# Relative-position biases through DRAM with the heads innermost and in blocks of 64 rows

**Trace summary.** One profiled execution on the slowest core, in us unless ns is written; L12 is line 12 of the kernel. 1 busy time (PEld: TensorE's weight loads), 2 busy tenths in 40 slices (PEclk: granted clock), 3 DMA queues, 4 the chain that ended last, 5 costly groups with the idle time before them and its releaser, 6 DMA issues.

```text
span 3495.9 us, 30943 instructions; the slowest of 8 cores (3481.1 to 3495.9 us)
## 1 busy us (share of the span) xinstructions
PE 1648.8 (47%) x7920; PEld 715.4 (20%) x7920; DVE 2101.4 (60%) x5165; ACT 801.4 (23%) x1266; POOL 1166.3 (33%) x1034
## 2 busy tenths in 40 slices
PE   4454454445545454454535545344554445445323
PEld 1222121212212122121212212121221212212100
DVE  1457567574666757567575656757566675756644
ACT  2232131312213131231313214131231313223000
POOL 0123333333333333333333333333333333334332
PEclk8666676666666676676666666666666666667555
DMA  9399999999999999999999999999999999999999
GB/s 174 52 178 170 181 171 170 180 168 179 169 177 174 170 179 169 182 169 167 181 169 182 169 182 170 167 183 168 182 170 179 175 170 178 168 180 171 172 169 158
DMA packets 165115, 596.29 MB, mean 171 GB/s; under 512 B 18000, under 2 KB 20176, under 8 KB 164944
## 3 DMA queue, kind: packets, MB, share of 16 engines
q0 software_dynamic: 154720, 550.57, 96.9%
q1 hardware_dynamic: 10224, 43.75, 3.6%
HBM read 1123.78 MB, written 20.97 MB: 327 GB/s over the span
## 4 chain that ended last, share of the span: by engine, by line
DMA 54%; PE 17%; issue 13%; DVE 12%; ACT 3%; POOL 2%; DVEq 0%; POOLq 0%; ACTq 0%; SPq 0%
DMA ring<-expt,fi 52%; PE psA L328 7%; PE psU L474 6%; DVE diagb L719 2%; DVE ring L709 2%; POOL ring L302 2%; PE psT L321 1%; ACT tb L502 1%; DMA wqkv<-wqkvT 1%; PE psT L409 1%; PE psA L399 1%; DVE ti L656 1%; PE psA L386 1%; DVE pk L675 1%; DVE xnb L624 1%
## 5 line engine op out<-in xcount | busy, mean ns | idle before, releaser
L709 DVE SCALAR_TENSOR_TENSOR ring<-ring,xnb 128x1024 bf16<-128x1024 bf16 x1024 | 1247.4, 1223 | 1151.0 <-DMA ring<-expt,fi 1149.3
L302 POOL DMA_INDIRECT ring<-expt,fi x1024 | 1160.4, 1133 | 2307.7 <-PE psU L474 1975.8
L474 PE MATMUL psU<-ring,diagb 128*128 128x512 bf16 x2048 | 840.3, 533 | 974.8 <-DVE diagb L719 918.2
L474 PEld LDWEIGHTS psU<-ring,diagb 128*128 128x128 bf16 x2048 | 219.2, 122 | 1253.5 <-issue 1198.2
L565 ACT ACTIVATE hg<-hd 128x4 f32<-128x4 f32 x256 | 52.6, 205 | 1438.4 <-DVE ring L709 1434.1
L719 DVE TENSOR_SCALAR diagb<-identb,hg,wall 128x128 bf16<-128x128 bf16 x1024 | 252.3, 319 | 0.5 <-ACT hg L565 0.5
L328 PE MATMUL psA<-wqkv,tb 128*128 128x512 bf16 x832 | 239.0, 441 | 14.6 <-DMA wqkv<-wqkvT 9.8
L386 PE MATMUL psA<-kring,r 64*128 64x384 bf16 x256 | 113.8, 444 | 270.3 <-DMA skr<-skd 195.8
L541 ACT ACTIVATE expb<-psA,nmax 128x384 bf16<-128x384 f32 x256 | 142.0, 579 | 238.3 <-DVE nmax L628 209.9
L565 ACT ACT_TABLE_LOAD x105 | 134.7, 1283 | 170.1 <-DVE ring L709 167.9
L321 PE MATMUL psT<-identb,nat 128*128 128x128 bf16 x800 | 70.8, 240 | 197.2 <-DVE nat L617 121.3
(11 more groups left out here) (68 smaller groups left out, 1498.7 us busy)
## 6 DMA issues: line engine op xcount, KB each, us to landing
ring<-expt,fi POOLq DMA_INDIRECT x1024
skd<-stg SPq DMA_DIRECT2D x16, 768.0 KB
skr<-skd SPq DMA_DIRECT2D x16, 768.0 KB, 11.4
xb<-xh SPq DMA_DIRECT2D x18, 512.0 KB, 15.8
out<-xb SPq DMA_DIRECT2D x16, 512.0 KB, 10.5
wqkv<-wqkvT POOLq DMA_DIRECT2D x3, 2048.0 KB, 35.6
wq<-wqT POOLq DMA_DIRECT2D x1, 4096.0 KB, 88.0
wout<-woutT POOLq DMA_DIRECT2D x1, 2048.0 KB, 59.6
```

What stands on the lines that cost most here:

```text
L302: e.indirect_dma_start(out=slot(u), out_offset=None, in_=expt[:, :], in_offset=IndirectOffsetOnAxis(ap=fi32[:, c:c + 1], axis=0),).then_in ...
L474: m = e.matmul(psU[:, 512 * half:512 * (half + 1)], diagb[:, d:d + 128], slot(i)[:, 1024 + 512 * half:1024 + 512 * (half + 1)], start=(s = ...
L709: e.scalar_tensor_tensor(out=dn, in0=dn, scalar=1.0, in1=xnb[:, D * (k % 2):D * (k % 2 + 1)], op0=AO.mult, op1=AO.mult, accum_out=hd[:, c: ...
```

**Old kernel.**

- Time, median of 3 (lowest to highest): 3498.15 us (3497.51 to 3501.35)
- The profiled execution's own time: 3497.66 us
- Its span on the slowest core (all cores): 3495.9 us (3481.1 to 3495.9)
- TensorE matmuls (PE), busy: 1648.8 us, 47%
- VectorE (DVE), busy: 2101.4 us, 60%
- ScalarE (ACT), busy: 801.4 us, 23%
- GpSimd (POOL), busy: 1166.3 us, 33%
- Granted TensorE clock, mean of that core: 0.667 of full speed
- HBM read and written: 1123.78 MB and 20.97 MB
- Chain that ended last: DMA 54%, PE 17%, issue 13%, DVE 12%

**Reference program.**

```python
qE = jnp.einsum('bhld,rd->bhlr', q, rel_emb)
rel_idx = jnp.clip(idx[None, :] - idx[:, None], -MAX_REL, MAX_REL) + MAX_REL
rel_scores = jnp.take_along_axis(qE, rel_idx[None, None, :, :], axis=3)
scores = (content + rel_scores) / math.sqrt(hd)
mask = (j > i) | (i - j >= LOCAL_WINDOW)
scores = jnp.where(mask[None, None], -jnp.inf, scores)
...
wd = expert_down[fi]
wu = expert_up[fi]
hidden = jax.nn.gelu(jnp.einsum('btd,bthkd->bthk', xn, wd), approximate=False)
hidden = hidden * jax.nn.relu(fs)
return jnp.einsum('bthk,bthkd->btd', hidden, wu)
```

**Patch.** The row in DRAM is now 128 blocks of 16 heads, block first, head innermost (2048 elements). ScalarE scatters the 65 scores of each head into 65 of these blocks, and only these 2080 bytes per row are written. The other 63 blocks of each row in DRAM are filled with zeros once, before the first tile. The read goes in two halves of 64 rows, each beginning with a shift of zero, with a row pitch that is one block shorter. A row has room for a shift of up to 63, so the two halves of the query tile lie at different columns: the upper half is added at one place and the lower at another, with two new identities that keep only the upper or the lower 64 rows. This takes three bias matmuls per head in place of two, and their operand is every 16th element. Two scratch tiles that lay in the tail of `skr` have their own memory.

```diff
-SKW = 192
+SKW = 128
 SKROW = NH * SKW
...
-    stg = sb("stg", [128, SKROW], BF16)
+    stg = sb("stg", [128, 65 * NH], BF16)
     skr = sb("skr", [128, SKROW], BF16)
+    eq = sb("eq", [128, 512], BF16)
+    scb = sb("scb", [128, 256], F32)
...
                 if n == 0:
+
                     e.wait_ge(s_stgz, 1)
+                    e.dma_start(out=skd.rearrange("(i w) -> i w", w=SKROW)[:, 65 * NH:SKROW],
+                                in_=skr[:, 0:63 * NH]).then_inc(s_skz, 16)
+                    e.wait_ge(s_skz, 16)
                 else:
-                    e.wait_ge(s_skr, 16 * n)
-                e.dma_start(out=skd.rearrange("(i w) -> i w", w=SKROW), in_=stg[:, :]).then_inc(s_skw, 16)
+                    e.wait_ge(s_skr, 32 * n)
+                e.dma_start(out=skd.rearrange("(i w) -> i w", w=SKROW)[:, 0:65 * NH], in_=stg[:, :]
+                            ).then_inc(s_skw, 16)
                 e.wait_ge(s_skw, 16 * (n + 1))
                 if n:
                     e.wait_ge(s_fi, 2 * n)
-                e.dma_start(out=skr[:, :],
-                            in_=bass.AP(skd.tensor, 0, [[SKROW - 1, 128], [1, SKROW]])).then_inc(s_skr, 16)
+                for half in range(2):
+                    e.dma_start(out=skr[64 * half:64 * (half + 1), :],
+                                in_=bass.AP(skd.tensor, 64 * half * SKROW, [[SKROW - NH, 64], [1, SKROW]])
+                                ).then_inc(s_skr, 16)
...
-                adds += [(128 * mid + 64, skr[:, SKW * i:SKW * i + 64]),
-                         (128 * cur, skr[:, SKW * i + 64:SKW * i + 192])]
-                for j, (o, a) in enumerate(adds):
-                    m = e.matmul(ps[:, o:o + a.shape[1]], identb[:, :], a, start=False,
+                    adds += [(128 * old, identb, maskb[:, 0:128])]
+
+                bias = skr.rearrange("p (c h) -> p c h", h=NH)[:, :, i]
+                adds += [(128 * mid + 64, ident3[:, 128:256], bias[:, 0:64]),
+                         (128 * cur, ident3[:, 128:256], bias[:, 64:128]),
+                         (128 * cur, ident3[:, 256:384], bias)]
+                for j, (o, w, a) in enumerate(adds):
+                    m = e.matmul(ps[:, o:o + a.shape[1]], w, a, start=False,
                                  stop=(j == len(adds) - 1), skip_group_check=True)
...
-                if i == 0 and n == 0:
-                    e.wait_ge(s_stgz, 1)
-                e.copy(out=stg.rearrange("p (a c r w) -> p a c r w", c=4, r=2, w=SKW)[:, i // 2, :, i % 2, 0:65],
-                       in_=PS[st.bank][:, 0:260].rearrange("p (h w) -> p h w", w=65)
+                v = stg.rearrange("p (x a c r) -> p x a c r", a=2, c=4, r=2)
+                e.copy(out=v[:, :, i // 2, :, i % 2],
+                       in_=PS[st.bank][:, 0:260].rearrange("p (c x) -> p x c", x=65)
                        ).then_inc(s_free[st.bank], 1)
```

More of the change, by code:

```diff
@@ L128, in build_core_program @@
     normwd = nc.dram_tensor("normwd", [128, D], F32, kind="ExternalInput").ap()
-    identd = nc.dram_tensor("identd", [128, 128], BF16, kind="ExternalInput").ap()
+    identd = nc.dram_tensor("identd", [128, 3 * 128], BF16, kind="ExternalInput").ap()
     iotad = nc.dram_tensor("iotad", [128, 8], BF16, kind="ExternalInput").ap()
@@ L152, in build_core_program @@
     normw = sb("normw", [128, D], F32)
-    identb = sb("identb", [128, 128], BF16)
+    ident3 = sb("ident3", [128, 3 * 128], BF16)
     iota8 = sb("iota8", [128, 8], BF16)
@@ L192, in build_core_program @@
     xsc = skr.bitcast(F32)[:, 0:1024]
-    eq = skr[:, 2048:2560]
-    scb = skr.bitcast(F32)[:, 1280:1536]
+    identb = ident3[:, 0:128]
     psA = [psal(f"psA{i}", [128, 512], F32) for i in range(4)]
@@ L214, in build_core_program @@
     s_xln = sem("s_xln")
-    s_skw, s_skr = sem("s_skw"), sem("s_skr")
+    s_skz, s_skw, s_skr = sem("s_skz"), sem("s_skw"), sem("s_skr")
     s_max = sem("s_max")
@@ L242, in sp @@
         e.dma_start(out=xtile(0), in_=xh[0:128, :]).then_inc(s_x[0], 16)
-        e.dma_start(out=identb[:, :], in_=identd).then_inc(s_const, 16)
+        e.dma_start(out=ident3[:, :], in_=identd).then_inc(s_const, 16)
         e.dma_start(out=relf[:, :], in_=relTd).then_inc(s_relf, 16)
@@ L321, in transposes @@
                 m = e.transpose(out=PS[st.bank][:, 128 * c:128 * (c + 1)],
-                                in_=src[:, 128 * c:128 * (c + 1)], identity=identb[:, :])
+                                in_=src[:, 128 * c:128 * (c + 1)], identity=identb)
             m.then_inc(s_full[st.bank], 1)
@@ L380, in pe @@
                     e.wait_ge(s_ones, 1)
-                    e.wait_ge(s_skr, 16 * (n + 1))
+                    e.wait_ge(s_skr, 32 * (n + 1))
                 take(st)
@@ L388, in pe @@
                          tile_position=(r, 0), skip_group_check=True)
-                adds = [(128 * cur, maskb[:, 128:256])]
+                adds = [(128 * cur, identb, maskb[:, 128:256])]
                 if n == 0:
-                    adds += [(128 * old, maskb[:, 256:384]), (128 * mid, maskb[:, 384:512])]
+                    adds += [(128 * old, identb, maskb[:, 256:384]), (128 * mid, identb, maskb[:, 384:512])]
                 elif n == 1:
-                    adds += [(128 * old, maskb[:, 512:640])]
+                    adds += [(128 * old, identb, maskb[:, 512:640])]
                 else:
-                    adds += [(128 * old, maskb[:, 0:128])]
-                adds += [(128 * mid + 64, skr[:, SKW * i:SKW * i + 64]),
-                         (128 * cur, skr[:, SKW * i + 64:SKW * i + 192])]
-                for j, (o, a) in enumerate(adds):
-                    m = e.matmul(ps[:, o:o + a.shape[1]], identb[:, :], a, start=False,
+                    adds += [(128 * old, identb, maskb[:, 0:128])]
[5 more added lines that the diff above has]
+                    m = e.matmul(ps[:, o:o + a.shape[1]], w, a, start=False,
                                  stop=(j == len(adds) - 1), skip_group_check=True)
@@ L409, in pe @@
                     m = e.transpose(out=PS[st.bank][:, 128 * j:128 * (j + 1)],
-                                    in_=expb[:, o:o + 128], identity=identb[:, :])
+                                    in_=expb[:, o:o + 128], identity=identb)
                 m.then_inc(s_full[st.bank], 1)
@@ L584, in dve @@
         e.memset(vring.rearrange("p (s x) -> p s x", x=65)[:, :, 64:65], 1.0).then_inc(s_ones, 1)
-        e.memset(stg[:, :], 0.0).then_inc(s_stgz, 1)
+        e.memset(skr[:, 0:63 * NH], 0.0).then_inc(s_stgz, 1)
         e.wait_ge(s_relf, 16)
@@ L718, in dve @@
                     d = 128 * ((GRP * i + j) % (2 * GRP))
-                    m = e.tensor_scalar(out=diagb[:, d:d + 128], in0=identb[:, :],
+                    m = e.tensor_scalar(out=diagb[:, d:d + 128], in0=identb,
                                         scalar1=hg[:, c:c + 1], scalar2=wall[:, c:c + 1],
@@ L751, in stage_inputs @@
         np.broadcast_to(np.asarray(L0_ffn_norm_w, np.float32)[None, :], (128, D)))
-    ident = np.eye(128, dtype=ml_dtypes.bfloat16)
+    ident = np.eye(128, dtype=np.float32)
+    upper = np.where(np.arange(128)[:, None] < 64, ident, np.float32(0))
+    ident = np.concatenate([ident, upper, ident - upper], axis=1).astype(ml_dtypes.bfloat16)
     iota = np.ascontiguousarray(
```

**Predicted.** The gather's DMA traffic was taken to bound the kernel. 35 us from the gather plus 3 from prologue transfers minus 2 for TensorE gave about 36 us saved: 3462 us expected, 3444 to 3486.

**Outcome.** Run time stayed within half a per cent, down by 0.46%.

The changed kernel takes 3481.84 us (median of 6 runs, 3481.03 to 3484.51) against 3497.86 us before (6 runs, 3496.94 to 3501.35): a ratio of 0.9954, 95% interval 0.9942 to 0.9967, so 16 us less. 36 us less had been forecast.

What follows compares the result with a forecast made beforehand.

Steps and rivals of the forecast that it cites:

- What bounds the steady state: Steady state: the gather of expert rows bounds the kernel, its queue alone occupying the 16 DMA engines for 96.9% of the span.
- Half the bytes, so about 35 us: Steady state: 260 KB written and 512 KB read per tile, not 768 KB twice, returns about 35 us over 15 tiles.
- The cost of the old traffic: Hardware queue before the change: 126 us for 43.75 MB, of which the skews are 25.2 MB, 72 us.
- The forecast's strongest rival: Transfers cost by row, nothing returns; strided operands starve the gather, say 2 us a tile: 3530 us; slower given 0.06.
- they shrink, but a zero fill is put before them, and I estimate 3 us saved net: Prologue chain: write and read, 11.49 and 10.73 us, shrink behind a 252 KB zero fill; 3 us saved net.
- 2 to 4 us in the prologue: Prologue: one added matmul per head and strided bias operands cost 2 to 4 us; nothing in steady state.

**Why it came out at 16 us and not at 36.**

The changed kernel is 16 us faster (3481.84 us against 3497.86, ratio 0.9954, 0.9942 to 0.9967), and this is a saving and a loss. As means over the cores, the stretch from the first gather of expert rows to the end became 27 us shorter (3329.4 to 3302.2 us), and the prologue before that gather 13 us longer (159.7 to 172.4 us). The forecast had 35 us for the saving, and in the prologue 3 us saved by the transfers less 2 for TensorE's added work, a gain of 1 us. So the main cause of the miss is the prologue, 14 of the 22 us by which the two parts differ from the forecast; the steady state has the other 8. (Means over cores give 14.5 us in all; the slowest cores of the two profiled executions are 15.8 us apart.)

**What bounds the steady state** was right. The gather's DMA traffic does, and the work on the other engines that was tried there cost nothing. A strided operand put into the old kernel left the stretch after the first gather at 3329.8 us; adjacent operands in the new kernel left it at 3302.2 us; and when TensorE's wait for the read was taken away, all but the first tile's 21 us of 175 us in all, that stretch did not get shorter (3304.1 us). With rows of 6 KB put back in that last kernel it grew to 3327.3 us. So the traffic taken off the DMA engines is what made the kernel faster.

**"Half the bytes, so about 35 us"** failed in size. The cost of the old traffic was judged nearly right: 72 us were forecast for the 16 tiles, and transfers of that size measured by themselves cost 75.2 us for 15 tiles. But half the bytes did not come at half the cost: with the sizes of the change 52.0 us are left, 69%. The writes of 2080-byte rows alone cost 24.4 us, nearly as much as the reads of rows twice as long, 25.7 us. The time of the packets did halve, from 69.1 to 35.5 us on each DMA engine; what is left beyond it, 16 of the 52.0 us, lies for the most part with the short writes, whose packets took 12.5 of the 24.4 us. Why they cost about twice their packets stays open. The number of rows (256 a tile), the number of transfers and their order were the same in the kernels with long and with short rows, so a cost by row, by transfer or by round trip was not told apart; and since a packet of 2080 bytes took 97 ns and one of 6 KB 287 ns, a cost by row does not show in the packets. The forecast's strongest rival, that the transfers cost by row and nothing returns, was therefore wrong as well: 27 us returned.

The Trainium skill, in "DMA: Bandwidth & Descriptors", section "Specifications", gives 512 bytes as the least transfer for line rate. All row lengths here lie above that, and the packet times agree with it. The cost to the kernel as a whole does not follow from it; there the measured 69% decides.

**The prologue's transfers: "they shrink, but a zero fill is put before them, and I estimate 3 us saved net"** failed. From the first of these transfers to the first score matmul it takes 25.4 us, and took 21.5: 4 us lost. The fill stands in the chain with 10.4 us on the slowest core, and write and read of half the bytes save little there. With the fill issued at the start of the program, that stretch was 20.1 us, only 1.4 us under the old one, although write and read then stood alone in it. The trace has the DMA engines full at that time (a share of 1.03 from 76 to 100 us before the change, 1.06 after, with the weights still loading), which is the likely reason; it was not tried without the weights.

**"2 to 4 us in the prologue" for TensorE's added work** failed by most, and it is the largest single loss: the first tile's score stage, from its first score matmul to the transposition of the attention output, took 32.6 us in place of 23.9. The forecast named both the third bias matmul of each head and the strided operands, but priced the matmul at its old 0.27 us and had no row for the stride. The main cause is the stride. With adjacent operands in the new kernel (so that the biases added are not the head's own) the stage takes 25.4 us and the kernel 3474.99 us; with strided operands in the old one it takes 30.7 us and the kernel 3505.18 us, a ratio of 1.0020 (1.0011 to 1.0029) to the old one. It works in two ways. At the lower clock the mask and bias matmuls of a head take 0.88 us strided, 0.65 us adjacent, and took 0.60 us with one fewer: 16 heads times 0.28 us are 4.5 us, of which the third matmul has 0.8. The remaining 4.2 us are put down to the clock: granted at 0.50, 1.2 GHz, through the whole stage on all cores wherever the operands are strided, and rising within the stage on all cores where they are adjacent. In the old kernel with strided operands the same sum leaves the same rest (6.8 us less 16 times 0.16). Why strided matmuls do not bring the clock up, while TensorE shows no gap, was not settled.

The Trainium skill, in "SBUF — State Buffer", section "Door 1: The DMA port swizzle", says that SBUF is read in lines of 16 bytes, so that a stride is free up to 8 bf16 elements and costs beyond. The operand here takes every 16th, and the measured 0.88 against 0.65 us agrees that it costs.

**The prologue counts in full**, and the forecast gave it small sums. It is 160 of 3490 us, but it runs as one chain with no gather beside it, so each of its us is one of the kernel. With the fill at the start and adjacent operands the first gather is back at 159.9 us and the kernel takes 3470.5 us; the saving left is that of the steady state.

**What to carry to other kernels.**

Where transfers share saturated DMA engines with a gather, do not take their cost to go with their bytes, not even when the packets do: here half the bytes kept 69% of the cost, and a run without the transfers showed it. Whether fewer rows or fewer transfers would return more was not tried. Walk through the stretch before the steady state by itself: a strided operand that is free beside bound DMA engines lengthens the chain there, and so does one more transfer. A layout that makes a DMA row compact hands its stride to the engine that reads it; see who reads it, and where that reader is alone in the chain.

**What was not expected of the hardware.**

- Beside the gather, 128 rows of 2080 bytes written cost 1.63 us a tile and 128 rows of 4 KB read 1.71 us, almost the same, although a packet of 2080 bytes took 97 ns and one of 4 KB 193 ns.
- At 1.2 GHz a strided bf16 operand (every 16th element) lengthened the matmuls of a head by 0.16 us for 192 columns, and the clock stayed at 1.2 GHz through a stage of 31 to 33 us, in which adjacent operands let it rise.
- TensorE stood still for 8 to 12 us in each later tile of the changed kernel until the biases had landed; taking that wait away left the time as it was (3304.1 against 3302.2 us after the first gather).
